# A ring of 32 slabs: TensorE's straight-line main work becomes an engine loop

## The chip, the core and the metric

The kernel runs on one core of a Trainium2 chip. The metric is device time in microseconds (us) of one execution; the kernel before takes 213.32 us (median of three runs). The engines are TensorE (PE; its weight loads are a row of their own, PEld), VectorE (DVE), ScalarE (ACT), GpSimd (POOL) and SyncE (SP). Sixteen DMA engines move data between HBM and the on-chip memories.

## What is computed

A recommender head over a batch of 2048. Three multi-hot inputs (25 genres, 2186 directors, 8030 actors) are averaged embeddings, a rate index is a lookup, and the four results of 64 numbers go through one linear layer:

```python
def _multihot_emb(idx_int, W):
    x = idx_int.astype(jnp.float32)
    emb = jnp.einsum('bv,ev->be', x, W)
    return emb / jnp.sum(x, axis=1, keepdims=True)
feats = jnp.concatenate((emb_rate[rate_idx], genre_emb, director_emb, actors_emb), axis=1)
return jnp.einsum('bf,ef->be', feats, W_lin) + b_lin
```

The multi-hot entries are int32 and 0 or 1 in practice. The kernel must also be right for other values: it looks whether any entry is larger and has a slow path ("wide") for that case, which isn't run here.

## The kernel before

**The stream.** All multi-hot columns are laid out as 80 chunks of 128 entries (17 of directors, one mixed, 62 of actors) for each of 16 blocks of 128 batch rows. Forty chunks of a block are a slab: 32 slabs, two to a block. GpSimd's queue brings them, cast to bf16, into a ring of 8 slots of 1280 KB (`load`, L201). Slot n % 8 is reloaded when TensorE has used slab n (`used`, or `act_mm` after a block's second slab) and VectorE has looked at it (`checked`). The last two slabs come in pieces: slab 30 in two halves (`next_landed`), slab 31 in five parts (`last_landed`, `LAST_PARTS`; the final part is four chunks).

**TensorE.** At the start it multiplies the 82 weight slots with the linear layer, in 11 groups of 8 slots, into product banks (L477); ScalarE and VectorE split each product into three bf16 parts (`hi_done`, `rest_done`, `mid_done`, `lo_done`). Then, for each of the 16 blocks, each chunk is the stationary operand of one matmul whose moving operand is that chunk's 193 weight columns (L451, in the helper `mm`): one matmul for the director tail, 17 for directors, two for the mixed chunk and its genres, 63 for actors, 83 in all. Results accumulate in the PSUM banks `dg` and `acts`, two of each in turn. The rates (one-hot times table, L524) are 16 products behind slab 0. All this is written out: 1328 matmuls of the main work one after the other, each wait with its own constant.

**VectorE** ORs every slab into `seen` (L369), and takes a block's sums out of the banks (`add_dirgen`, `add_act`). **SyncE** loads the weights, stores blocks 0 to 14 in one transfer and block 15 in another (L178), and at the end reads the verdict of the look (`wide`), as TensorE and VectorE do.

Of the kernel before, what the change touches and what calls it, by code (L numbers as in the profile page):

```python
# [14 lines left out]
P = 128  # L15
E = 64
RATES, GENRES, DIRECTORS, ACTORS = 6, 25, 2186, 8030
BATCH = 2048
NB = 16
# [11 lines left out]
UPPER = P // 2  # L31
CHUNKS = DIR_CHUNKS + 1 + ACT_CHUNKS
SLAB = 40
# [14 lines left out]
GROUP = 8  # L48
# [16 lines left out]
def rec_head(nc, x_stream, x_dirtail, w_pairs, small, out):  # L65
    with ExitStack() as ctx:  # L66
# [6 lines left out]
        def sem(name):  # L73
            return ctx.enter_context(nc.semaphore(name))
# [48 lines left out]
        def slots(region):  # L123
            return region[:, :, :].rearrange("p t (a e) -> p (t a) e", e=E)

        product_banks = [spare[0], spare[1], rates_ps[:, 0:GROUP, :], rates_ps[:, GROUP:2 * GROUP, :],
                         slots(acts[1]), slots(dg[1]), slots(acts[0]), slots(dg[0])]

        HOT_BANKS = 4
        hot_banks = [b[0:HOTS, :, :].rearrange("p a e -> p (a e)") for b in product_banks[4:]]  # L130

        landed = [sem(f"x_landed_{r}") for r in range(RING)]
        next_landed = [sem(f"x_next_to_last_landed_{h}") for h in range(2)]
        last_landed = [sem(f"x_last_landed_{i}") for i in range(len(LAST_PARTS))]
        w_landed = [sem(f"w_landed_{i}") for i in range(2)]
# [30 lines left out]
        def _(sp):  # L166
# [6 lines left out]

            rows = out.rearrange("(p b) e -> p b e", b=NB)
            for i, (lo, hi) in enumerate(((0, NB - 1), (NB - 1, NB))):
                sp.wait_ge(dg_merged, 2 * hi)
                sp.wait_ge(act_merged, hi)
                sp.dma_start(rows[:, lo:hi], out_sb[:, lo:hi, :]).then_inc(out_done[i], 16)  # L178
# [49 lines left out]
        def _(act):  # L228
# [17 lines left out]
            for i, (lo, hi) in enumerate(GROUPS):  # L246
                act.wait_ge(product_mm, i + 1)
                nc.scalar.copy(w_parts[:, lo:hi, 0:E], product_banks[i % 8][:, 0:hi - lo, :]).then_inc(hi_done, 1)  # L248
                if i >= 1:
                    group_mid(i - 1)  # L250
# [28 lines left out]
        def _(dve):  # L279
# [37 lines left out]
            for i, (lo, hi) in enumerate(GROUPS):  # L317
                dve.wait_ge(hi_done, i + 1)
                if i >= 2:
                    dve.wait_ge(lo_done, i - 1)  # L320
                nc.vector.tensor_tensor(w_rest[:, i % 2, 0:hi - lo, :], product_banks[i % 8][:, 0:hi - lo, :], w_parts[:, lo:hi, 0:E],  # L321
                                        ALU.subtract).then_inc(rest_done, 1)
                if i >= 1:
                    group_lo(i - 1)
# [12 lines left out]
            def add_dirgen(q):  # L337
                dve.wait_ge(dg_mm, q + 1)
                if q:
                    dve.wait_ge(dg_merged, 2 * q)  # L340
                summed_up(dg[q % 2], slice(0, 2), inv_dg[:, :, :], sums_dg[:, :, :], dg_inverted, dg_summed)
                dve.wait_ge(dg_inverted, q + 1)
                dve.wait_ge(dg_summed, q + 1)
                if q == 0:
                    dve.wait_ge(rate_ready, 1)
                nc.vector.scalar_tensor_tensor(out_sb[:, q, :], sums_dg[:, 0, :], inv_dg[:, 0, :], rate_terms[:, q, :],  # L346
                                               ALU.mult, ALU.add).then_inc(dg_merged, 1)
                dve.wait_ge(dg_merged, 2 * q + 1)
                nc.vector.scalar_tensor_tensor(out_sb[:, q, :], sums_dg[:, 1, :], inv_dg[:, 1, :], out_sb[:, q, :],  # L349
                                               ALU.mult, ALU.add).then_inc(dg_merged, 1)  # L350

            def add_act(q):
                dve.wait_ge(act_mm, q + 1)
                if q:
                    dve.wait_ge(act_merged, q)
                summed_up(acts[q % 2], slice(0, 1), inv_act[:, :], sums_act[:, :, :], act_inverted, act_summed)
                dve.wait_ge(act_inverted, q + 1)
                dve.wait_ge(act_summed, q + 1)
                dve.wait_ge(dg_merged, 2 * q + 2)
                nc.vector.scalar_tensor_tensor(out_sb[:, q, :], sums_act[:, 0, :], inv_act[:, :], out_sb[:, q, :],  # L360
                                               ALU.mult, ALU.add).then_inc(act_merged, 1)
# [21 lines left out]
            for h in range(2):  # L383
                dve.wait_ge(next_landed[h], 16)
                if h:
# [21 lines left out]
            for i in range(2):  # L407
                dve.wait_ge(parts_step, i + 2)
                nc.vector.tensor_tensor(gathered, gathered, words(2, i), ALU.bitwise_or).then_inc(parts_step, 1)
            dve.wait_ge(last_landed[4], 16)  # L410
            dve.wait_ge(parts_step, 4)
# [34 lines left out]
        def _(pe):  # L446
            pe.sem_inc(wide_used, 1)


# [15 lines left out]
            for i, (lo, hi) in enumerate(GROUPS):  # L465
                if i >= 8:
                    pe.wait_ge(rest_done, i - 7)
                if i == 0:
                    pe.wait_ge(table_ready, 1)
                if i >= 4:  # L470
                    pe.wait_ge(onehot_ready, min(i - 3, HOT_BANKS))
                for pair in range(lo // 2, hi // 2):
                    if pair == W_FIRST:
                        pe.wait_ge(w_landed[1], 16)
                    at = 2 * pair - lo
                    block_of = DIR_DIR if pair < W_FIRST else ACT_GEN if pair == PAIRS - 1 else ACT_ACT
                    last = nc.tensor.matmul(product_banks[i % 8][:, at:at + 2, :].rearrange("p s e -> p (s e)"), w32[:, pair, :],  # L477
                                            lin_block[:, block_of, :], start=True, stop=True)
                last.then_inc(product_mm, 1)

            pe.wait_ge(tail_landed, 16)
            pe.wait_ge(constants, 2)
            for q in range(NB):
                dg_q, acts_q = dg[q % 2], acts[q % 2]
                if q == 0:
                    pe.wait_ge(rest_done, 8)
                    pe.wait_ge(lo_done, 1)
                elif q >= 2:
                    pe.wait_ge(dg_merged, 2 * q - 2)
                mm(dg_q, 0, tail_bf[:, q * P:(q + 1) * P], W_DIRTAIL, True, rows=slice(0, 1))  # L490
                for s in range(SLABS):
                    n = q * SLABS + s
                    slot = n % RING
                    for j in range(SLAB):
                        c = s * SLAB + j
                        entries = ring[:, slot, j * P:(j + 1) * P]
                        if n == TOTAL - 1:
                            for i, (lo, hi) in enumerate(LAST_PARTS):
                                if lo == j:
                                    pe.wait_ge(last_landed[i], 16)  # L500
                        elif n == TOTAL - 2:
                            if j % HALF == 0:
                                pe.wait_ge(next_landed[j // HALF], 16)
                        elif j == 0:
                            pe.wait_ge(landed[slot], 16 * (n // RING) + 16)
                        if q == 0 and (c == 0 or (c + W_STREAM) % GROUP == 0):
                            pe.wait_ge(lo_done, (c + W_STREAM) // GROUP + 1)
                        if c < SHARED:
                            mm(dg_q, 0, entries, c + W_STREAM)
                        elif c == SHARED:  # L510
                            if q == 0:
                                pe.wait_ge(lo_done, len(GROUPS))
                            mm(dg_q, 0, ring[UPPER:P, slot, j * P:(j + 1) * P], W_DIRTAIL, rows=slice(UPPER, P))
                            mm(dg_q, 1, entries, W_GENRE).then_inc(dg_mm, 1)
                            if q >= 2:
                                pe.wait_ge(act_merged, q - 1)
                            mm(acts_q, 0, entries, c + W_STREAM, True)
                        else:
                            last = mm(acts_q, 0, entries, c + W_STREAM)
                    last.then_inc(act_mm if s == SLABS - 1 else used, 1)  # L520
                    if n == 0:
                        pe.wait_ge(onehot_ready, HOT_BANKS)
                        for t in range(NB):
                            last = nc.tensor.matmul(rates_ps[:, t, :], onehot[:, t * P:(t + 1) * P], rate_table, start=True, stop=True)  # L524
                        last.then_inc(rate_mm, 1)

# [90 lines left out]
```

## Time and profile before

| | |
|---|---|
| three runs, median (lowest, highest) | 213.32 us (213.25, 213.32) |
| the profiled execution | 213.27 us |
| its span | 211.48 us |
| TensorE busy | 157.2 us, 74% |
| VectorE busy | 139.5 us, 66% |
| ScalarE, GpSimd busy | 20.5 and 20.6 us, 10% each |
| read from HBM, written | 86.76 MB, 0.52 MB |

The span is what the profiler saw from the first to the last instruction; 1.79 us of the profiled execution lie around it. Busy shares are averages over the span.

### The profile page before, as it was taken

The numbers are of one execution on the slowest core, as the hardware profiler recorded it, in microseconds if no ns is written. First come the engines' busy times: TensorE is split into PE (matmuls) and PEld (weight loads), VectorE is DVE, ScalarE is ACT, GpSimd is POOL, SyncE is SP. The second block draws the span as 40 slices with busy tenths as digits, with TensorE's granted clock in tenths as the row PEclk, the third lists the DMA queues.
The fourth block names the chain that finished last, engine by engine and source line by source line (L and its number), as shares of the span: only waits on it lengthen the run. The fifth ranks groups of instructions, "written<-read, shape, count | busy, mean of one in ns | idle before, by whom it ended". The sixth has DMA issues, their size and how long they took to land.

```text
span 211.5 us, 3443 instructions
## 1 busy us (share of the span) xinstructions
PE 157.2 (74%) x1484; PEld 137.6 (65%) x1484; DVE 139.5 (66%) x198; ACT 20.5 (10%) x38; POOL 20.6 (10%) x43
## 2 busy tenths in 40 slices
PE   0789679999996856597655856778584777858974
PEld 0469569999994845586654745667483666748862
DVE  1608995899996737485673737576472857647994
ACT  2158730000000000000000000000000000000043
POOL 7200001100100000001000000000114000000000
PEclk9999978799997899969998899969889996997998
DMA  6999999999999999999999999999999999999990
GB/s 193 304 322 217 216 217 213 216 215 213 216 217 216 217 217 218 215 213 217 218 217 213 218 217 211 217 214 215 217 217 218 217 217 211 218 217 207 211 233 19
DMA packets 6094, 45.54 MB, mean 215 GB/s; under 512 B 832, under 2 KB 1216, under 8 KB 2112
## 3 DMA queue, kind: packets, MB, share of 16 engines
q0 software_dynamic: 5360, 41.95, 94.7%
q1 hardware_dynamic: 720, 3.39, 4.2%
q8 instruction: 11, 0.18, 0.3%
q14 instruction: 3, 0.02, 0.0%
HBM read 86.76 MB, written 0.52 MB: 413 GB/s over the span
## 4 chain that ended last, share of the span: by engine, by line
DMA 63%; PE 3%; DVE 2%; POOL 1%; issue 1%; ACT 0%; ACTq 0%; DVEq 0%; POOLq 0%
DMA ring<-x_stream 63%; PE acts L451 3%; DVE seen L369 1%; POOL ring L224 1%; ACT junk L261 0%; DVE sums_dg L334 0%; DVE seen L412 0%; DVE out_sb L346 0%; DVE sums_act L334 0%; PE products L529 0%; DVE inv_dg L333 0%; DVE wide L415 0%; ACTq L66 0%; DVE out_sb L360 0%; DVE out_sb L349 0%
## 5 line engine op out<-in xcount | busy, mean ns | idle before, releaser
L369 DVE TENSOR_TENSOR seen<-seen,ring 128x2560 uint32<-128x2560 uint32 x30 | 84.7, 2825 | 49.4 <-DMA ring<-x_stream 49.0
L451 PE MATMUL acts<-w_parts,ring 128*128 128x193 bf16 x1008 | 96.3, 254 | 15.5 <-DMA ring<-x_stream 15.5
L451 PEld LDWEIGHTS acts<-w_parts,ring 128*128 128x128 bf16 x1008 | 89.3, 101 | 20.2 <-DMA ring<-x_stream 19.4
L451 PE MATMUL dirgen<-w_parts,ring 128*128 128x193 bf16 (+1 forms) x304 | 40.5, 290 | 26.7 <-DMA ring<-x_stream 25.5
L451 PEld LDWEIGHTS dirgen<-w_parts,ring 128*128 128x128 bf16 (+1 forms) x304 | 30.8, 112 | 35.7 <-DMA ring<-x_stream 27.3
L201 POOL DMA_DIRECT2D ring<-x_stream x30 | 16.0, 545 | 132.1 <-PE acts L451 96.4
L261 ACT ACTIVATE junk<-ring,minus_one 128x1536 bf16<-128x1536 uint16 (+1 forms) x2 | 2.3, 1148 | 166.1 <-DMA ring<-x_stream 166.1
L334 DVE TENSOR_REDUCE sums_dg<-dirgen 128x128 f32<-128x384 f32 x16 | 8.6, 537 | 0.0
L346 DVE SCALAR_TENSOR_TENSOR out_sb<-sums_dg,inv_dg,rate_terms 128x64 f32<-128x64 f32 x16 | 4.5, 284 | 4.6 <-ACT rate_terms L254 3.0
L312 DVE TENSOR_TENSOR w_parts<-w_rest,w_parts 128x512 bf16<-128x512 f32 (+1 forms) x11 | 7.0, 646 | 0.1
L244 ACT CAST w_parts<-w_rest 128x512 bf16<-128x512 f32 (+1 forms) x11 | 6.5, 591 | 2.9 <-DVE w_rest L321 2.7
L321 DVE TENSOR_TENSOR w_rest<-products,w_parts 128x512 f32<-128x512 f32 x4 | 2.7, 689 | 6.2 <-ACT w_parts L248 6.0
L360 DVE SCALAR_TENSOR_TENSOR out_sb<-sums_act,inv_act,out_sb 128x64 f32<-128x64 f32 x16 | 4.6, 285 | 1.8 <-issue 0.4
L451 PE MATMUL dirgen<-w_parts,tail_bf 1*128 1x193 bf16 x16 | 4.1, 256 | 2.1 <-DVE w_rest L321 2.1
L334 DVE TENSOR_REDUCE sums_act<-acts 128x64 f32<-128x192 f32 x16 | 5.4, 338 | 0.0
L349 DVE SCALAR_TENSOR_TENSOR out_sb<-sums_dg,inv_dg,out_sb 128x64 f32<-128x64 f32 x16 | 4.6, 285 | 0.7 <-DVE out_sb L346 0.2
L460 PE MATMUL acts<-identity,hots 128*7 128x128 f32 x16 | 3.8, 414 | 1.2 <-DVE hots L300 1.2
L451 PEld LDWEIGHTS dirgen<-w_parts,tail_bf 1*128 1x128 bf16 x16 | 1.5, 91 | 4.6 <-issue 4.6
L455 PE MATMUL products<-small_sb 64*6 64x64 f32 x2 | 0.4, 290 | 5.2 <-DMA small_sb<-small 5.2
L524 PE MATMUL rates<-small_sb,onehot 7*128 7x64 f32 x32 | 4.0, 281 | 0.0
L477 PE MATMUL products<-lin_block,w 128*128 128x128 f32 x32 | 4.0, 278 | 0.0
L524 PEld LDWEIGHTS rates<-small_sb,onehot 7*128 7x128 f32 x32 | 3.8, 194 | 0.2 <-issue 0.2
(61 smaller groups left out, 66.7 us busy)
## 6 DMA issues: line engine op xcount, KB each, us to landing
ring<-x_stream POOLq DMA_DIRECT2D x30, 1280.0 KB, 43.2
w<-w_pairs SPq DMA_DIRECT2D x1, 2048.0 KB, 14.5
ring<-x_stream POOLq DMA_DIRECT2D x2, 640.0 KB, 41.9
ring<-x_stream POOLq DMA_DIRECT2D x2, 384.0 KB, 42.1
w<-w_pairs SPq DMA_DIRECT2D x1, 576.0 KB, 3.9
out<-out_sb SPq DMA_DIRECT2D x1, 480.0 KB, 6.1
ring<-x_stream POOLq DMA_DIRECT2D x1, 256.0 KB, 44.1
ring<-x_stream POOLq DMA_DIRECT2D x2, 128.0 KB, 44.9
```

The lines of the kernel that those rows point to most:

```text
L201: nc.gpsimd.dma_start(ring[:, n % RING, :], x_stream[n]).then_inc(landed[n % RING], 16)
L244: nc.scalar.copy(w_parts[:, lo:hi, E:2 * E], w_rest[:, i % 2, 0:hi - lo, :]).then_inc(mid_done, 1)
L312: nc.vector.tensor_tensor(w_parts[:, lo:hi, 2 * E:3 * E], w_rest[:, i % 2, 0:hi - lo, :], w_parts[:, lo:hi, E:2 * E], ALU.subtract).then_i ...
L334: nc.vector.tensor_reduce(sums, region[:, tiles, 0:3 * E].rearrange("p t (k e) -> p t e k", k=3), AX_X, ALU.add).then_inc(summed, 1)
L346: nc.vector.scalar_tensor_tensor(out_sb[:, q, :], sums_dg[:, 0, :], inv_dg[:, 0, :], rate_terms[:, q, :], ALU.mult, ALU.add).then_inc(dg_m ...
L349: nc.vector.scalar_tensor_tensor(out_sb[:, q, :], sums_dg[:, 1, :], inv_dg[:, 1, :], out_sb[:, q, :], ALU.mult, ALU.add).then_inc(dg_merge ...
L360: nc.vector.scalar_tensor_tensor(out_sb[:, q, :], sums_act[:, 0, :], inv_act[:, :], out_sb[:, q, :], ALU.mult, ALU.add).then_inc(act_merge ...
L369: nc.vector.tensor_tensor(seen[:, :], seen[:, :], ring[:, n % RING, :].bitcast(U32), ALU.bitwise_or).then_inc(checked, 1)
L451: return nc.tensor.matmul(region[:, t, 0:MOVING], entries, w_parts[rows, slot, 0:MOVING], start=start, stop=False, skip_group_check=True)
L460: last = nc.tensor.matmul(hot_banks[q // HOT_BANKS][:, at * P:(at + 1) * P], hots[:, q, :], identity[:, :], start=True, stop=True)
L477: last = nc.tensor.matmul(product_banks[i % 8][:, at:at + 2, :].rearrange("p s e -> p (s e)"), w32[:, pair, :], lin_block[:, block_of, :], ...
L524: last = nc.tensor.matmul(rates_ps[:, t, :], onehot[:, t * P:(t + 1) * P], rate_table, start=True, stop=True)
```

## The change

The four rounds of the ring (8 slabs, 4 blocks each) become the four passes of a loop that runs on TensorE itself (`pe.Fori`). Its body is the straight-line code of one round. For that, every wait of a round must have the same form in every round:

- waits that grew with the block compare with a value that is worked out from the loop's counter; where the first blocks had no wait, the counters `dg_merged` and `act_merged` start at 4 and 2, so that the wait is there and passes;
- slots 6 and 7 hold slabs that come whole in rounds 0 to 2 and in pieces in round 3. SyncE waits for the right semaphore and passes it on as one count (`begin`); parts 1 to 3 of the last slab pass through SyncE too (`parts_in`, which start at 4). The second half of slab 30 and the last part of slab 31 now count on the slot's own semaphore, which TensorE waits for directly;
- the rates' product leaves slab 0 and moves between the weight products, ahead of the wait for the second weight load. Their tensor is therefore no product bank any more: six product tensors remain of seven, and a group's bank is used again after six groups, not eight.

```diff
+        product_banks = [spare[0], spare[1], slots(acts[1]), slots(dg[1]), slots(acts[0]), slots(dg[0])]
+        BANKS = len(product_banks)
+        next_landed = [sem("x_half_landed"), landed[RING - 2]]
+        last_landed = [sem(f"x_part_landed_{i}") for i in range(len(LAST_PARTS) - 1)] + [landed[RING - 1]]
+        begin = [sem(f"slot_may_begin_{i}") for i in range(2)]
+        ROUNDS = TOTAL // RING
+        ROUND_BLOCKS = RING // SLABS
+        parts_in = {i: sem(f"part_in_{i}") for i in range(1, len(LAST_PARTS) - 1)}
+        PART_AHEAD, DG_AHEAD, ACT_AHEAD = ROUNDS, 4, 2
...
+            for i in range(ROUNDS - 1):
+                for slot in range(2):
+                    sp.wait_ge(landed[RING - 2 + slot], 16 * i + 16)
+                    sp.sem_inc(begin[slot], 1)
+            sp.wait_ge(next_landed[0], 16)
+            sp.sem_inc(begin[0], 1)
             for i, (lo, hi) in enumerate(((0, NB - 1), (NB - 1, NB))):
-                sp.wait_ge(dg_merged, 2 * hi)
-                sp.wait_ge(act_merged, hi)
+                if i == 1:
+                    sp.wait_ge(last_landed[0], 16)
+                    sp.sem_inc(begin[1], 1)
+                    for part in parts_in:
+                        sp.wait_ge(last_landed[part], 16)
+                        sp.sem_inc(parts_in[part], 1)
+                sp.wait_ge(dg_merged, DG_AHEAD + 2 * hi)
+                sp.wait_ge(act_merged, ACT_AHEAD + hi)
...
+            pe.sem_inc(dg_merged, DG_AHEAD)
+            pe.sem_inc(act_merged, ACT_AHEAD)
+            for part in parts_in.values():
+                pe.sem_inc(part, PART_AHEAD)
...
+                if i >= BANKS:
+                    pe.wait_ge(rest_done, i - BANKS + 1)
+                if i >= 2:
+                    pe.wait_ge(onehot_ready, min(i - 1, HOT_BANKS))
                 for pair in range(lo // 2, hi // 2):
                     if pair == W_FIRST:
+                        pe.wait_ge(onehot_ready, HOT_BANKS)
+                        for t in range(NB):
+                            last = nc.tensor.matmul(rates_ps[:, t, :], ...)
+                        last.then_inc(rate_mm, 1)
                         pe.wait_ge(w_landed[1], 16)
...
+            with pe.Fori(0, ROUNDS) as i:
+                for b in range(ROUND_BLOCKS):
+                    q = i * ROUND_BLOCKS + b
+                    dg_q, acts_q = dg[b % 2], acts[b % 2]
+                    if b == 0:
+                        pe.wait_ge(rest_done, BANKS)
+                        pe.wait_ge(lo_done, 1)
+                    pe.wait_ge(dg_merged, DG_AHEAD - 2 + 2 * q)
+                    mm(dg_q, 0, tail_bf[:, bass.ds(q * P, P)], W_DIRTAIL, True, rows=slice(0, 1))
+                    for s in range(SLABS):
+                        slot = b * SLABS + s
+                        for j in range(SLAB):
+                            c = s * SLAB + j
+                            entries = ring[:, slot, j * P:(j + 1) * P]
+                            if j == 0 and slot >= RING - 2:
+                                pe.wait_ge(begin[slot - (RING - 2)], i + 1)
+                            if slot < RING - 2 and j == 0 or slot == RING - 2 and j == HALF or slot == RING - 1 and j == LAST_PARTS[-1][0]:
+                                pe.wait_ge(landed[slot], 16 * i + 16)
+                            if slot == RING - 1:
+                                for part in parts_in:
+                                    if LAST_PARTS[part][0] == j:
+                                        pe.wait_ge(parts_in[part], i + 2)
+                            if b == 0 and (c == 0 or (c + W_STREAM) % GROUP == 0):
+                                pe.wait_ge(lo_done, (c + W_STREAM) // GROUP + 1)
+                            if c < SHARED:
+                                mm(dg_q, 0, entries, c + W_STREAM)
+                            elif c == SHARED:
...
+                                pe.wait_ge(act_merged, ACT_AHEAD - 1 + q)
+                                mm(acts_q, 0, entries, c + W_STREAM, True)
+                            else:
+                                last = mm(acts_q, 0, entries, c + W_STREAM)
+                        last.then_inc(act_mm if s == SLABS - 1 else used, 1)
```

Elsewhere VectorE's waits on `dg_merged` and `act_merged` grow by the same 4 and 2, and its waits for the second half of slab 30 and the last part of slab 31 by three whole rounds (64 in place of 16).

## Rows read from the trace of the kernel before

**Rows 1.** The chain of waits in order of time: start us, us, what

```profile
64.55 43.70 DMA ring<-x_stream
108.25 0.05 issue
108.30 3.59 PE acts L451 x40
111.89 0.28 issue
112.17 44.77 DMA ring<-x_stream
```

**Rows 2.** DMA issues: target, queue, count, KB each, median us to landing

```profile
ring<-x_stream POOLq DMA_DIRECT2D x30, 1280.0 KB, 43.2
...
small_sb<-small SPq DMA_DIRECT2D x1, 172.5 KB, 3.9
```

**Rows 3.** VectorE's look at slabs 8 to 29: start us, us, [idle before]

```profile
65.71 2.83 DVE L369 TENSOR_TENSOR seen<-seen,ring 128x2560 uint32<-128x2560 uint32 x1 [1.70 <-DMA ring<-x_stream]
...
150.90 2.83 DVE L369 TENSOR_TENSOR seen<-seen,ring 128x2560 uint32<-128x2560 uint32 x1 [3.19 <-DMA ring<-x_stream]
156.97 2.83 DVE L369 TENSOR_TENSOR seen<-seen,ring 128x2560 uint32<-128x2560 uint32 x1 [1.30 <-DMA ring<-x_stream]
163.71 2.82 DVE L369 TENSOR_TENSOR seen<-seen,ring 128x2560 uint32<-128x2560 uint32 x1 [3.91 <-DMA ring<-x_stream]
...
175.84 2.83 DVE L369 TENSOR_TENSOR seen<-seen,ring 128x2560 uint32<-128x2560 uint32 x1 [3.23 <-DMA ring<-x_stream]
182.25 2.82 DVE L369 TENSOR_TENSOR seen<-seen,ring 128x2560 uint32<-128x2560 uint32 x1 [1.54 <-DMA ring<-x_stream]
...
194.31 2.83 DVE L369 TENSOR_TENSOR seen<-seen,ring 128x2560 uint32<-128x2560 uint32 x1 [1.30 <-DMA ring<-x_stream]
```

**Rows 4.** DMA queues over the span: packets, MB, share of 16 engines

```profile
q0 software_dynamic: 5360, 41.95, 94.7%
...
q8 instruction: 11, 0.18, 0.3%
```

**Rows 5.** The same for 155 to 165 us, the instruction queue

```profile
q8 instruction: 1, 0.02, 0.6%
```

**Rows 6.** The same for 178 to 184 us

```profile
q8 instruction: 1, 0.02, 0.9%
```

**Rows 7.** The same for 195 to 200 us

```profile
q8 instruction: 1, 0.02, 1.2%
```

**Rows 8.** Groups of TensorE's main matmuls: count, then busy us and mean ns

```profile
L451 PE MATMUL acts<-w_parts,ring 128*128 128x193 bf16 x1008 | 96.3, 254 | 15.5 <-DMA ring<-x_stream 15.5
L451 PE MATMUL dirgen<-w_parts,ring 128*128 128x193 bf16 (+1 forms) x304 | 40.5, 290 | 26.7 <-DMA ring<-x_stream 25.5
...
L451 PE MATMUL dirgen<-w_parts,tail_bf 1*128 1x193 bf16 x16 | 4.1, 256 | 2.1 <-DVE w_rest L321 2.1
```

**Rows 9.** Busy time, share of the span and instructions of each engine

```profile
PE 157.2 (74%) x1484; PEld 137.6 (65%) x1484; DVE 139.5 (66%) x198; ACT 20.5 (10%) x38; POOL 20.6 (10%) x43
```

**Rows 10.** Timeline of the end: start us, us, engine, line

```profile
200.99 8.79 SPq L178 DMA_DIRECT2D out<-out_sb  x2
...
202.31 0.97 PEld L451 LDWEIGHTS acts<-w_parts,ring 128*128 128x128 bf16 x12 [0.20 <-DMA ring<-x_stream]
...
207.32 0.51 PE L451 MATMUL acts<-w_parts,ring 128*128 128x193 bf16 x4 [0.41 <-DMA ring<-x_stream]
...
208.00 0.51 PE L451 MATMUL acts<-w_parts,ring 128*128 128x193 bf16 x4 [0.17 <-DMA ring<-x_stream]
...
209.31 0.19 PE L529 MATMUL products<-ones_f,worst 128*1 128x1 f32 x2 [0.57 <-ACT junk L261]
```

**Rows 11.** Timeline of the start

```profile
32.46 4.01 PE L524 MATMUL rates<-small_sb,onehot 7*128 7x64 f32 x32
...
34.67 0.54 POOL L201 DMA_DIRECT2D ring<-x_stream  x1 [28.24 <-DVE seen L369]
```

More of the change, by code:

```diff
@@ L124, in slots @@
             return region[:, :, :].rearrange("p t (a e) -> p (t a) e", e=E)
-        product_banks = [spare[0], spare[1], rates_ps[:, 0:GROUP, :], rates_ps[:, GROUP:2 * GROUP, :],
-                         slots(acts[1]), slots(dg[1]), slots(acts[0]), slots(dg[0])]
+        product_banks = [spare[0], spare[1], slots(acts[1]), slots(dg[1]), slots(acts[0]), slots(dg[0])]
+        BANKS = len(product_banks)
         HOT_BANKS = 4
-        hot_banks = [b[0:HOTS, :, :].rearrange("p a e -> p (a e)") for b in product_banks[4:]]
+        hot_banks = [b[0:HOTS, :, :].rearrange("p a e -> p (a e)") for b in product_banks[2:]]
         landed = [sem(f"x_landed_{r}") for r in range(RING)]
-        next_landed = [sem(f"x_next_to_last_landed_{h}") for h in range(2)]
-        last_landed = [sem(f"x_last_landed_{i}") for i in range(len(LAST_PARTS))]
+        next_landed = [sem("x_half_landed"), landed[RING - 2]]
[5 more added lines that the diff above has]
+        PART_AHEAD, DG_AHEAD, ACT_AHEAD = ROUNDS, 4, 2
         w_landed = [sem(f"w_landed_{i}") for i in range(2)]
@@ L247, in _ @@
                 act.wait_ge(product_mm, i + 1)
-                nc.scalar.copy(w_parts[:, lo:hi, 0:E], product_banks[i % 8][:, 0:hi - lo, :]).then_inc(hi_done, 1)
+                nc.scalar.copy(w_parts[:, lo:hi, 0:E], product_banks[i % BANKS][:, 0:hi - lo, :]).then_inc(hi_done, 1)
                 if i >= 1:
@@ L320, in _ @@
                     dve.wait_ge(lo_done, i - 1)
-                nc.vector.tensor_tensor(w_rest[:, i % 2, 0:hi - lo, :], product_banks[i % 8][:, 0:hi - lo, :], w_parts[:, lo:hi, 0:E],
+                nc.vector.tensor_tensor(w_rest[:, i % 2, 0:hi - lo, :], product_banks[i % BANKS][:, 0:hi - lo, :], w_parts[:, lo:hi, 0:E],
                                         ALU.subtract).then_inc(rest_done, 1)
@@ L339, in add_dirgen @@
                 if q:
-                    dve.wait_ge(dg_merged, 2 * q)
+                    dve.wait_ge(dg_merged, DG_AHEAD + 2 * q)
                 summed_up(dg[q % 2], slice(0, 2), inv_dg[:, :, :], sums_dg[:, :, :], dg_inverted, dg_summed)
@@ L347, in add_dirgen @@
                                                ALU.mult, ALU.add).then_inc(dg_merged, 1)
-                dve.wait_ge(dg_merged, 2 * q + 1)
+                dve.wait_ge(dg_merged, DG_AHEAD + 2 * q + 1)
                 nc.vector.scalar_tensor_tensor(out_sb[:, q, :], sums_dg[:, 1, :], inv_dg[:, 1, :], out_sb[:, q, :],
@@ L354, in add_act @@
                 if q:
-                    dve.wait_ge(act_merged, q)
+                    dve.wait_ge(act_merged, ACT_AHEAD + q)
                 summed_up(acts[q % 2], slice(0, 1), inv_act[:, :], sums_act[:, :, :], act_inverted, act_summed)
@@ L358, in add_act @@
                 dve.wait_ge(act_summed, q + 1)
-                dve.wait_ge(dg_merged, 2 * q + 2)
+                dve.wait_ge(dg_merged, DG_AHEAD + 2 * q + 2)
                 nc.vector.scalar_tensor_tensor(out_sb[:, q, :], sums_act[:, 0, :], inv_act[:, :], out_sb[:, q, :],
@@ L383, in _ @@
             for h in range(2):
-                dve.wait_ge(next_landed[h], 16)
+                dve.wait_ge(next_landed[h], 16 * ROUNDS if h else 16)
                 if h:
@@ L409, in _ @@
                 nc.vector.tensor_tensor(gathered, gathered, words(2, i), ALU.bitwise_or).then_inc(parts_step, 1)
-            dve.wait_ge(last_landed[4], 16)
+            dve.wait_ge(last_landed[4], 16 * ROUNDS)
             dve.wait_ge(parts_step, 4)
@@ L465, in _ @@
             for i, (lo, hi) in enumerate(GROUPS):
-                if i >= 8:
-                    pe.wait_ge(rest_done, i - 7)
+                if i >= BANKS:
+                    pe.wait_ge(rest_done, i - BANKS + 1)
                 if i == 0:
                     pe.wait_ge(table_ready, 1)
-                if i >= 4:
-                    pe.wait_ge(onehot_ready, min(i - 3, HOT_BANKS))
+                if i >= 2:
+                    pe.wait_ge(onehot_ready, min(i - 1, HOT_BANKS))
                 for pair in range(lo // 2, hi // 2):
                     if pair == W_FIRST:
+                        pe.wait_ge(onehot_ready, HOT_BANKS)
+                        for t in range(NB):
+                            last = nc.tensor.matmul(rates_ps[:, t, :], onehot[:, t * P:(t + 1) * P], rate_table, start=True, stop=True)
+                        last.then_inc(rate_mm, 1)
                         pe.wait_ge(w_landed[1], 16)
@@ L476, in _ @@
                     block_of = DIR_DIR if pair < W_FIRST else ACT_GEN if pair == PAIRS - 1 else ACT_ACT
-                    last = nc.tensor.matmul(product_banks[i % 8][:, at:at + 2, :].rearrange("p s e -> p (s e)"), w32[:, pair, :],
+                    last = nc.tensor.matmul(product_banks[i % BANKS][:, at:at + 2, :].rearrange("p s e -> p (s e)"), w32[:, pair, :],
                                             lin_block[:, block_of, :], start=True, stop=True)
@@ L482, in _ @@
             pe.wait_ge(constants, 2)
[L483 to L525, printed above, removed]
@@ new lines, in _ @@
+            with pe.Fori(0, ROUNDS) as i:
[25 more added lines that the diff above has]
+                            elif c == SHARED:
+                                if b == 0:
+                                    pe.wait_ge(lo_done, len(GROUPS))
+                                mm(dg_q, 0, ring[UPPER:P, slot, j * P:(j + 1) * P], W_DIRTAIL, rows=slice(UPPER, P))
+                                mm(dg_q, 1, entries, W_GENRE).then_inc(dg_mm, 1)
+                                pe.wait_ge(act_merged, ACT_AHEAD - 1 + q)
[3 more added lines that the diff above has]
+                        last.then_inc(act_mm if s == SLABS - 1 else used, 1)
```

## The prediction

> **What bounds the kernel now.** I read the chain of waits first, in order of time. Its long pieces are ring transfers of about 44 us from issue to landing, with one slab of TensorE work (40 matmuls, 3.59 us) between one and the next [rows 1]. That relay looks as if TensorE released the transfers at the last moment. The issues show that it doesn't: a ring transfer takes 43.2 us to land in the median [rows 2], while slabs arrive one every 6.07 us (VectorE's look at slab n starts when it is in: 150.90 to 156.97 [rows 3]). So 43.2 / 6.07 = 7.1 slabs stand in the queue whenever one is issued, and about six of them, 37 us of transfer, are still ahead of it. The stream is fed by a full queue; TensorE is merely the one who hands back a slot. It has 3.59 us of work per 6.07 us [rows 1, 3].
>
> The second thing to see is what shares the DMA engines with the stream. Queue q0 has 94.7% of sixteen engines' span; beside it q8 carries instructions, 11 packets, 0.18 MB, 0.3% [rows 4]. So one packet is 0.003 x 16 x 211.5 / 11 = 0.92 us of one engine. A slab counts as landed when its slowest engine is through, so such a packet can move the landing by most of its time if it meets the engine that is already last, and by nothing if it meets another.
>
> The landings show both. From 65.71 (slab 8) to 150.90 fourteen steps take 85.19 us, 0.21 more than 14 x 6.07. Then 156.97 to 163.71 is 6.74 us, 0.67 too long, and 175.84 to 182.25 is 6.41, 0.34 too long [rows 3]. In each of these two stretches exactly one of q8's packets runs [rows 5, 6]. From 156.97 to 194.31 six steps take 37.34 us against 36.42: 0.92 us lost. A third late packet runs in 195 to 200 us [rows 7], where slabs come in halves and parts and its share can't be read. So the last transfers land about 1 us later than a stream of 6.07 us steps would.
>
> Whose instructions are these? TensorE issues 1008 + 304 + 16 = 1328 matmuls in the main work and as many weight loads [rows 8], of 1484 pairs in all [rows 9]. That is 2968 records for 11 packets, 270 a packet or at most 61 bytes each; the other engines have 475 records together. Nearly all of q8 is TensorE.
>
> **The change part by part.** *The loop.* A round holds 332 matmuls and 332 weight loads: 664 records, 664 / 270 = 2.5 packets, near 3 with its waits and register work. What stays outside is 156 pairs, 312 records, 1.2 packets. If code once fetched is run again from where it lies, the kernel needs about 4 packets, all in the first 65 us, and the last seven go, with the three late ones among them. Bounds on the gain: seven packets spread evenly over sixteen engines are 7 x 0.92 / 16 = 0.40 us; all slips since 65.71, 0.21 + 0.92 = 1.13 us, and as much as the larger slip, 0.67, for the packet near 197 us give 1.8 us. I take the 0.92 us read directly from the two late slips.
>
> The Trainium skill (Runtime: NRT & Kernel Launch, Instruction fetch mechanics) speaks against this: it says that a taken branch whose target is outside the current window of two 16 KiB pages forces a fetch. It gives TensorE room for 128 KiB of instructions in the same section, and by that a body of 664 x 61 bytes, 40 KB, would stay; by the first sentence it would be fetched again each round (the second rival). No row here shows a backward branch.
>
> *The three back edges.* Their price is unknown. Below: nothing. Above: a fetch that waits for a packet under load, for which the nearest rows are the packet's own 0.92 us [rows 4] and the 3.9 us from issue to landing of a 172.5 KB load [rows 2]. Even 3 x 3.9 us falls where TensorE has 2.5 us to spare in each slab, and a slot handed back 4 us late still finds six slabs, 37 us, in the queue. Cost: 0. Without that queue it would be up to 12 us.
>
> *Waits on register values*: two per block and one per slab, some twenty a round, each with some register work; TensorE's 2.5 us per slab covers them, and what queues behind them are matmuls whose data is not there yet. In the last part the value is worked out while part 3 runs. 0.
>
> *Relays.* In every round slots 6 and 7 begin on a word from SyncE; in the last, parts 1 to 3 too. The final part is waited for directly. Before, part 3's matmuls run 207.32 to 207.83 and the final four 208.00 to 208.51 [rows 10]: 0.17 us of slack. A relay is two hops; the one from a landing to TensorE is 0.05, from TensorE's end to GpSimd's issue 0.28 [rows 1]. So 0.1 to 0.56 us, of which 0 to 0.39 reaches the end; I take 0.1 us on the path, near the lower. SyncE's queue: the 480 KB store stands ahead of the word for slot 7; it is issued at 200.99 and the first part is used from 202.31 on [rows 10], so it is out of the way. If act 14's merge came over 1.3 us later, slot 7 would start late.
>
> *Leaving the loop*: the last verdict matmul starts at 209.31, waiting for ScalarE, 0.8 us after the final chunk [rows 10]. A branch that falls through hides there; a fetch of 0.9 to 3.9 us would show 0.1 to 3.1.
>
> *Six banks and the earlier rates.* The rates' 4.01 us of matmuls [rows 11] move from behind slab 0 to ahead of the second half of the weight products: up to 4.0 us later for the split weights and slab 0, and as much for a bank that isn't free yet. GpSimd's next load, at 34.67 [rows 11], goes to 38.7 or 42.7, and slab 8, which it fetches, is only seen at 65.71 [rows 3], behind seven others, so that it begins to move near 65.71 - 6.07 = 59.6. Slack 17 us; cost 0. Initial increments of counters: 0.
>
> Sum against the profiled execution, 213.27 us (span 211.48 and 1.79 around it; the median of the three runs is 213.32): 213.27 - 0.92 + 0.1 = 212.45, so 212.5 us.
>
> **The rivals.**
> *1, forecast: the body stays, packets fall from 11 to 4 or 5.* 212.5, own range 211.9 to 212.9. Chance 0.57.
>
> *2, slower: the body is fetched anew each round.* Then a round takes its 3 packets, one or two for the branch's target and one past the end: 1.2 + 4 x 4.5 = 19. Eight more packets cost 8 x 0.92 / 16 = 0.46 if spread; if each late engine is met once more, one packet's 0.92; at the 0.31 per packet of the last three, 2.5. I take 0.92: 214.2. For it: the trace shows fetching in step with execution, some 270 records a packet, which a short buffer would show too. Against it: TensorE's fetches never stop it in the trace, so it holds at least one packet ahead. It decides against the kernel from about 15 packets on. Chance 0.2.
>
> *3, no change: DMA bound, packets stay about 11 (some refetched), or those that remain meet the last engine as now, or a relay of 0.5 us eats half of it.* 213.3. For it: of the eight packets ahead of 155 us, those after slab 8 moved the landings by 0.2 in all, so most packets are free. Chance 0.2.
>
> *4, slower: the end of the loop needs a fetch.* +0.1 to 3.1 on the verdict, less the gain: 212.6 to 215.6. Chance 0.03.
>
> **Numbers.** 0.2% (0.43 us) is about what a measurement can tell from no change. Faster 0.57, same 0.2, slower 0.23 (rival 2 and most of 4). For 8 in 10 the range takes the forecast from its low side, 211.9, and reaches through rival 3 to the middle of rival 2, 214.3.
>
> **What would show it.** Right: q8 with 4 to 6 packets, none in the last 100 us; ring landings in even steps of 6.07 to the end; the same GB/s. The loop's stalls show as TensorE idle without a release near 64, 112 and 160 us and nothing follows. Wrong: q8 at 11 or more; a landing step that is long where no packet ran (then the slips were not the fetches); a final part whose four matmuls start well after it landed, or a verdict matmul that waits for nothing shown.

## The result and the profile after

The changed kernel takes 212.26 us (median of six runs, 212.13 to 212.36) against 213.32 us for the kernel before on the same chip: a ratio of 0.9949, 95% interval [0.9939, 0.9959], 0.5% faster. Its profiled execution took 212.36 us with a span of 210.6 us, 0.91 us less than the one of before. The forecast was 212.5.

The DMA queues of the kernel after (packets, MB, share of sixteen engines), to be held against [rows 4]:

```profile
q0 software_dynamic: 5360, 41.95, 95.1%
...
q8 instruction: 4, 0.07, 0.1%
```

The stream is the same to the packet; of eleven instruction packets four are left. Between 70 and 200 us the profile has no line for q8 at all. VectorE's look at the slabs in the kernel after (start us, us, idle before), to be held against [rows 3]:

```profile
65.95 2.82 DVE L389 TENSOR_TENSOR seen<-seen,ring 128x2560 uint32<-128x2560 uint32 x1 [1.04 <-DMA ring<-x_stream]
...
150.99 2.83 DVE L389 TENSOR_TENSOR seen<-seen,ring 128x2560 uint32<-128x2560 uint32 x1 [3.28 <-DMA ring<-x_stream]
157.02 2.83 DVE L389 TENSOR_TENSOR seen<-seen,ring 128x2560 uint32<-128x2560 uint32 x1 [1.21 <-DMA ring<-x_stream]
163.10 2.83 DVE L389 TENSOR_TENSOR seen<-seen,ring 128x2560 uint32<-128x2560 uint32 x1 [3.25 <-DMA ring<-x_stream]
...
175.27 2.83 DVE L389 TENSOR_TENSOR seen<-seen,ring 128x2560 uint32<-128x2560 uint32 x1 [3.27 <-DMA ring<-x_stream]
181.30 2.83 DVE L389 TENSOR_TENSOR seen<-seen,ring 128x2560 uint32<-128x2560 uint32 x1 [1.26 <-DMA ring<-x_stream]
...
193.46 2.83 DVE L389 TENSOR_TENSOR seen<-seen,ring 128x2560 uint32<-128x2560 uint32 x1 [1.29 <-DMA ring<-x_stream]
```

At 157 us the two kernels are level (156.97 and 157.02). From there six steps take 36.44 us and no longer 37.34 [rows 3]; the two long steps, into 163.71 and 182.25, are gone. That is 0.90 us, and the end moves with it: the verdict's last matmul starts at 208.40 us and no longer at 209.31. The timeline of the end, after (start us, us, engine, line, idle before), beside [rows 10]:

```profile
200.13 8.75 SPq L198 DMA_DIRECT2D out<-out_sb  x2
...
206.42 0.72 ACT L281 ACTIVATE junk<-ring,minus_one 128x512 bf16<-128x512 uint16 x1 [1.24 <-DMA ring<-x_stream]
206.47 0.28 PEld L475 LDWEIGHTS acts<-w_parts,ring 128*128 128x128 bf16 x4 [0.56 <-SPq L195]
206.48 1.12 PE L475 MATMUL acts<-w_parts,ring 128*128 128x193 bf16 x8 [0.34 <-SPq L195]
...
207.07 0.43 DVE L432 TENSOR_TENSOR seen<-seen,ring 128x256 uint32<-128x256 uint32 x1 [0.82 <-DMA ring<-x_stream]
207.09 0.28 PEld L475 LDWEIGHTS acts<-w_parts,ring 128*128 128x128 bf16 x4 [0.33 <-DMA ring<-x_stream]
...
208.40 0.19 PE L552 MATMUL products<-ones_f,worst 128*1 128x1 f32 x2 [0.57 <-ACT junk L281]
```

ScalarE sees part 3 by itself at 206.42; TensorE, through SyncE's relay, starts on it at 206.48. The last part is in at 207.07 and TensorE loads its first weights at 207.09; before, it started at 208.00 [rows 10]. The verdict's last matmul follows 1.3 us later in both.

### The profile page after: what moved, and what is told of

It is laid out like the page before. It is cut to its first block, busy times and chain, and to the rows that moved or that the text cites. A ratio compares the mean times of both kernels' runs of the same rounds, so it can differ in the third digit from the quotient of the medians.

```text
span 210.6 us, 3540 instructions
## 1 busy us (share of the span) xinstructions
PE 157.0 (75%) x1484; PEld 139.2 (66%) x1484; DVE 139.4 (66%) x198; ACT 20.4 (10%) x38; POOL 20.6 (10%) x43
## 4 chain that ended last, share of the span: by engine, by line
DMA 63%; PE 4%; DVE 2%; POOL 1%; issue 1%; ACT 0%; ACTq 0%; SPq 0%; DVEq 0%; POOLq 0%
DMA ring<-x_stream 63%; PE acts L475 3%; DVE seen L389 1%; POOL ring L244 1%; ACT junk L281 0%; DVE sums_dg L354 0%; DVE seen L432 0%; DVE out_sb L366 0%; DVE sums_act L354 0%; PE products L552 0%; DVE inv_dg L353 0%; DVE wide L435 0%; ACTq L66 0%; DVE out_sb L380 0%; SPq L186 0%
## 5 line engine op out<-in xcount | busy, mean ns | idle before, releaser
L475 PE MATMUL acts<-w_parts,ring 128*128 128x193 bf16 x1008 | 98.1, 257 | 19.2 <-DMA ring<-x_stream 16.1
L475 PEld LDWEIGHTS acts<-w_parts,ring 128*128 128x128 bf16 x1008 | 91.0, 102 | 24.0 <-DMA ring<-x_stream 18.7
L475 PE MATMUL dirgen<-w_parts,ring 128*128 128x193 bf16 (+1 forms) x304 | 36.1, 268 | 25.4 <-DMA ring<-x_stream 17.3
L475 PEld LDWEIGHTS dirgen<-w_parts,ring 128*128 128x128 bf16 (+1 forms) x304 | 27.9, 104 | 33.1 <-DMA ring<-x_stream 18.8
L341 DVE TENSOR_TENSOR w_rest<-acts,w_parts 128x512 f32<-128x512 f32 (+1 forms) x4 | 2.4, 592 | 4.6 <-ACT w_parts L268 4.4
L505 PE MATMUL acts<-lin_block,w 128*128 128x128 f32 x26 | 5.4, 360 | 0.0
L505 PEld LDWEIGHTS acts<-lin_block,w 128*128 128x128 f32 x26 | 4.8, 266 | 0.1
L505 PE MATMUL dirgen<-lin_block,w 128*128 128x128 f32 x24 | 4.5, 350 | 0.0
L505 PEld LDWEIGHTS dirgen<-lin_block,w 128*128 128x128 f32 x24 | 4.3, 270 | 0.0
```

The costliest lines, as they stand in the source:

```text
L475: return nc.tensor.matmul(region[:, t, 0:MOVING], entries, w_parts[rows, slot, 0:MOVING], start=start, stop=False, skip_group_check=True)
L505: last = nc.tensor.matmul(product_banks[i % BANKS][:, at:at + 2, :].rearrange("p s e -> p (s e)"), w32[:, pair, :], lin_block[:, block_of, ...
```

## The experiments

The theory: TensorE's instruction packets (transfers of 16 KB of its code, the rows of q8) share the DMA engines with the stream, and those that fall on an engine that is already behind move the end. The main rival: the gain comes from one of the other edits (rates earlier, six banks, relays). Each ratio is against the kernel before on the same chip.

**Everything but the loop.**

```diff
-            with pe.Fori(0, ROUNDS) as i:
+            for i in range(ROUNDS):
```

> Every edit of the change but the loop: relays, counters, six banks, earlier rates, with the four rounds written out for TensorE. Theory (TensorE's instruction packets delay the slowest DMA engine): q8 back at 11 packets, long landing steps again near 160 and 180 us, 213.2 to 213.4 us, same as before. Rival (the other edits give the gain: earlier rates, other banks, waits): 212.2 to 212.4 with q8 at 11.

Measured 213.29 us, ratio 1.0005 [0.9996, 1.0014]: no change. Its instruction queue, and the looks at the slabs:

```profile
q8 instruction: 11, 0.18, 0.3%
```

```profile
156.76 2.83 DVE L389 TENSOR_TENSOR seen<-seen,ring 128x2560 uint32<-128x2560 uint32 x1 [1.27 <-DMA ring<-x_stream]
163.62 2.83 DVE L389 TENSOR_TENSOR seen<-seen,ring 128x2560 uint32<-128x2560 uint32 x1 [4.03 <-DMA ring<-x_stream]
...
175.76 2.82 DVE L389 TENSOR_TENSOR seen<-seen,ring 128x2560 uint32<-128x2560 uint32 x1 [3.23 <-DMA ring<-x_stream]
182.11 2.82 DVE L389 TENSOR_TENSOR seen<-seen,ring 128x2560 uint32<-128x2560 uint32 x1 [1.48 <-DMA ring<-x_stream]
...
194.25 2.83 DVE L389 TENSOR_TENSOR seen<-seen,ring 128x2560 uint32<-128x2560 uint32 x1 [1.30 <-DMA ring<-x_stream]
```

Eleven packets are back, and with them the long steps: 6.86 and 6.35 us, and 37.49 us for the six steps. The gain needs the loop; relays, counters, banks and the earlier rates together cost or save no more than the interval leaves, about 0.3 us.

**A loop body twice as long.**

```diff
-            with pe.Fori(0, ROUNDS) as i:
-                for b in range(ROUND_BLOCKS):
+            with pe.Fori(0, ROUNDS // 2) as two:
+                for half in range(2):
+                    i = two * 2 + half
+                    for b in range(ROUND_BLOCKS):
```

> Two rounds written out in a loop of two passes: a body of 1328 matmul and weight-load records, twice as long. Theory, if the body still stays where it lies: 6 to 8 packets, none after about 115 us, no long landing step late, 212.2 to 212.6. If a taken branch over more than two packets' worth of code fetches again: 11 or more packets, 213.2 or over. Rival that each packet costs alike (1.06 us for 7 packets, 0.15 each): 212.6 to 212.8.

Measured 212.08 us, ratio 0.9945 [0.993, 0.996], with six packets in the span:

```profile
q8 instruction: 6, 0.10, 0.2%
```

The body, 1328 matmul and weight-load records and by estimate some hundred others, is over five packets long at the prediction's 270 records a packet. The sixth packet runs at 99.6 us, none follows until 210 us, and the second pass begins near 112 us: the body is run a second time from where it lies. Two more packets than the changed kernel add nothing that shows; at a like price for each, 0.15 us, they would add 0.30, a ratio of 0.9963, just outside the interval.

**More code, first try: semaphore increments on TensorE**, written out in the kernel before, and inside the loop of the changed kernel.

```diff
                         entries = ring[:, slot, j * P:(j + 1) * P]
+                        if j < 32:
+                            pe.sem_inc(filler, 1)
+                            pe.sem_inc(filler, 1)
```

> The kernel before with 64 filler increments of an unused semaphore per slab on TensorE, 2048 more records. Theory: about 19 packets; 0.5 to 1.2 us slower than before, 213.8 to 214.5, with more long landing steps, if TensorE's work per slab stays under 6.07 us. Rival (packets cost nothing): 213.3. If the fillers take over 38 ns each, TensorE itself becomes the bound, and time goes to 220 or more; the next kernel tells.

> The changed kernel with the same 64 fillers per slab, run 2048 times but written 512 times. Theory: 6 to 7 packets, all in the first 70 us, 212.2 to 212.5, no loss against the changed kernel. Rival (fillers, not their fetching, cost): slower by as much as the kernel before is by its fillers.

Measured 353.99 and 357.34 us: the fillers made TensorE the bound in both (busy 92 and 93% of the span, the stream's share down to 60%), so the two say nothing of the packets' price. They do count them, 19 written out and 6 in the loop. In the loop, weight loads with two fillers between them stand 0.30 us apart:

```profile
101.46 0.10 PEld L476 LDWEIGHTS acts<-w_parts,ring 128*128 128x128 bf16 x1 [0.19 <-issue]
101.76 0.10 PEld L476 LDWEIGHTS acts<-w_parts,ring 128*128 128x128 bf16 x1 [0.20 <-issue]
102.06 0.10 PEld L476 LDWEIGHTS acts<-w_parts,ring 128*128 128x128 bf16 x1 [0.20 <-issue]
```

**Second try: tiny matmuls**, in the kernel before, in the loop, and in a body of two rounds, which then holds some 2390 records.

```diff
                         entries = ring[:, slot, j * P:(j + 1) * P]
+                        if j >= 25:
+                            for _ in range(2):
+                                one = w_parts[:, W_STREAM, ONES:ONES + 1]
+                                nc.tensor.matmul(spare[1][0:1, 7, 0:1], one, one, start=True, stop=True, ...)
```

> The kernel before with 30 tiny matmuls (one weight column, one moving column, into an unused corner of a bank) behind the later chunks of each slab: 1920 more records of TensorE, written out. Theory: 18 to 19 instruction packets, several engines delayed a third time, 213.6 to 214.4 us, as long as TensorE stays under 6.07 us a slab. Rival (the packets cost nothing and the gain came with the loop in another way): 213.3.

> The changed kernel with the same 30 tiny matmuls per slab inside its loop: as many run, a quarter are written. Theory: 6 packets, all before 80 us, 212.1 to 212.5, no slower than the changed kernel. Rival (the tiny matmuls cost, not their fetching): slower than the changed kernel by as much as the kernel before is slowed by its own.

> Two passes over a body of two rounds with the tiny matmuls: some 2390 records, 9.3 packets of 256 records. If the loop's code stays only while it fits in eight packets (128 KiB): the second pass fetches again, 15 to 20 packets, 213.3 to 214.4. If more stays: 10 or 11 packets, all in the first half, 212.2 to 213.0. A stall at the back edge near 112 us should not show in the time in either case.

Measured 301.76, 299.07 and 302.64 us: again TensorE became the bound (busy 95 to 96%). None of the expected times allowed for that, only the first named it as a condition, and the times are no evidence. The counts are: 19 packets written out, 6 in the loop of one round, 21 in the loop of two rounds. So the longest body is fetched again, and its back edge (the jump from the body's end to its start) shows what that looks like on TensorE:

```profile
q8 instruction: 21, 0.34, 0.4%
```

```profile
163.69 0.34 PE L475 MATMUL acts<-w_parts,ring 128*128 128x193 bf16 x1
167.08 0.34 PE L475 MATMUL dirgen<-w_parts,tail_bf 1*128 1x193 bf16 x1 [3.05 <-issue]
```

3.05 us in which nothing that the profile shows was waited for, and three packets of q8 between 160 and 176 us. In the changed kernel the second back edge looks like this:

```profile
108.77 3.31 PE L475 MATMUL acts<-w_parts,ring 128*128 128x193 bf16 x37
112.01 0.25 PE L475 MATMUL dirgen<-w_parts,tail_bf 1*128 1x193 bf16 x1
```

No gap at all: the next round's first matmul follows the last one of the round before. The same holds at the other two back edges, near 64 and 161 us.

**Another engine's code.** ScalarE waits from about 34 to 201 us. Here it runs 1200 increments of an unused semaphore meanwhile, in the changed kernel; once written out, once as a loop.

```diff
+            for _ in range(1200):                     # written out
+                act.sem_inc(filler, 1)
+            with act.Fori(0, 30) as _:                # or: as a loop
+                for _ in range(40):
+                    act.sem_inc(filler, 1)
             act.wait_ge(constants, 1)
             act.wait_ge(last_landed[0], 16)
```

> The changed kernel with 1200 filler increments of an unused semaphore written out on ScalarE, which otherwise waits from about 38 to 201 us. TensorE's code is unchanged. Theory (any engine's instruction packets delay a DMA engine, and the slowest one sets the end): some 9 or 10 more packets of 8 KB on the other instruction queue; at half the price of a 16 KB packet, 4 to 5 us slower if they all meet one DMA engine, 0 to 1 us if they are spread. Rival (only TensorE's own code matters): 212.3.

> The control to the written-out fillers on ScalarE: the same 1200 increments, as 30 passes of a loop of 40. Theory (fetching, not executing, is what costs): one or two packets more than the changed kernel has, 212.1 to 212.4. Rival (the increments themselves, or a busy ScalarE, cost): 213.7 to 214.0, as when they are written out.

Written out: 213.91 us, ratio 1.0033 [1.0022, 1.0045], that is 0.8% above the changed kernel's 0.9949. As a loop: 212.23 us, 0.994 [0.9925, 0.9955], the changed kernel's own. TensorE's four packets are the same in both; the other instruction queue, q14, has 13 packets of 8 KB in the span in the one and 4 in the other:

```profile
q14 instruction: 13, 0.11, 0.1%
```

```profile
q14 instruction: 4, 0.03, 0.0%
```

The looks at the slabs with the written-out fillers:

```profile
77.92 2.82 DVE L392 TENSOR_TENSOR seen<-seen,ring 128x2560 uint32<-128x2560 uint32 x1 [3.40 <-DMA ring<-x_stream]
84.31 2.83 DVE L392 TENSOR_TENSOR seen<-seen,ring 128x2560 uint32<-128x2560 uint32 x1 [1.61 <-DMA ring<-x_stream]
90.38 2.83 DVE L392 TENSOR_TENSOR seen<-seen,ring 128x2560 uint32<-128x2560 uint32 x1 [3.25 <-DMA ring<-x_stream]
96.78 2.82 DVE L392 TENSOR_TENSOR seen<-seen,ring 128x2560 uint32<-128x2560 uint32 x1 [1.59 <-DMA ring<-x_stream]
103.16 2.83 DVE L392 TENSOR_TENSOR seen<-seen,ring 128x2560 uint32<-128x2560 uint32 x1 [3.56 <-DMA ring<-x_stream]
109.23 2.83 DVE L392 TENSOR_TENSOR seen<-seen,ring 128x2560 uint32<-128x2560 uint32 x1 [1.30 <-DMA ring<-x_stream]
115.62 2.82 DVE L392 TENSOR_TENSOR seen<-seen,ring 128x2560 uint32<-128x2560 uint32 x1 [3.56 <-DMA ring<-x_stream]
122.01 2.83 DVE L392 TENSOR_TENSOR seen<-seen,ring 128x2560 uint32<-128x2560 uint32 x1 [1.61 <-DMA ring<-x_stream]
```

Five steps of 6.38 to 6.40 us and two of 6.07: a long step adds 0.32 us, which is the whole length of such a packet's record (0.322 us), and none of it is given back. The time fell between the two that were expected (4 to 5 us if all packets met one engine, under 1 us if they were spread); the engines below show why.

**Which packets cost.** Six packets late in time, or nine early ones?

```diff
+            def one_round(i): ...                     # the loop's body
+            with pe.Fori(0, ROUNDS - 1) as i:         # the last round written out
+                one_round(i)
+            one_round(ROUNDS - 1)
...
+            one_round(0)                              # or: the first two written out
+            one_round(1)
+            with pe.Fori(2, ROUNDS) as i:
+                one_round(i)
```

> Three rounds in the loop, the fourth written out behind it: about 7 packets, three of them after 160 us, as late as the three of the kernel before. If a packet costs where it meets an engine that an earlier packet has already delayed, and the first eight meet eight different ones: no long landing step after 160 us, 212.1 to 212.4. If late packets cost because they are late: about 0.9 us, 213.1 to 213.3. If each costs alike (1.06 us for 7): 0.4, 212.7.

> Two rounds written out, then a loop of two passes over a third copy: about 9 packets, the last near 120 us. If the ninth meets the engine that the first one delayed: one long landing step of up to 0.9 us near its time and 212.3 to 213.1; none of the packets after the eighth missing, nothing late. If only packets after 155 us cost: 212.1 to 212.4. If each costs alike: 5 x 0.15, 213.0.

With the last round written out: 212.4 us, 0.9947 [0.9934, 0.9961], six packets:

```profile
q8 instruction: 6, 0.10, 0.2%
```

The fifth runs between 175 and 181 us, the sixth between 195 and 200, as late as the costly ones of before:

```profile
174.97 2.82 DVE L389 TENSOR_TENSOR seen<-seen,ring 128x2560 uint32<-128x2560 uint32 x1 [3.26 <-DMA ring<-x_stream]
181.26 2.82 DVE L389 TENSOR_TENSOR seen<-seen,ring 128x2560 uint32<-128x2560 uint32 x1 [1.51 <-DMA ring<-x_stream]
187.25 2.83 DVE L389 TENSOR_TENSOR seen<-seen,ring 128x2560 uint32<-128x2560 uint32 x1 [3.17 <-DMA ring<-x_stream]
193.32 2.82 DVE L389 TENSOR_TENSOR seen<-seen,ring 128x2560 uint32<-128x2560 uint32 x1 [1.30 <-DMA ring<-x_stream]
```

One step of 6.29 us, followed by one of 5.99, which together are 0.15 us over two of 6.07; slab 29 is seen at 193.32, 0.14 us ahead of the changed kernel. Being late is not what costs.

With the first two written out: 213.42 us, 0.9993 [0.9984, 1.0002], nine packets. All of the gain is lost, and it is lost in one place:

```profile
q8 instruction: 9, 0.15, 0.3%
```

```profile
150.86 2.83 DVE L389 TENSOR_TENSOR seen<-seen,ring 128x2560 uint32<-128x2560 uint32 x1 [3.21 <-DMA ring<-x_stream]
158.61 2.83 DVE L389 TENSOR_TENSOR seen<-seen,ring 128x2560 uint32<-128x2560 uint32 x1 [2.98 <-DMA ring<-x_stream]
164.07 2.83 DVE L389 TENSOR_TENSOR seen<-seen,ring 128x2560 uint32<-128x2560 uint32 x1 [2.63 <-DMA ring<-x_stream]
...
194.46 2.83 DVE L389 TENSOR_TENSOR seen<-seen,ring 128x2560 uint32<-128x2560 uint32 x1 [1.34 <-DMA ring<-x_stream]
```

Two steps of together 13.21 us for 12.14 in the stretch of the ninth packet, which is the one that q8 shows between 150 and 160 us; afterwards steps are even again, and slab 29 is seen 1.00 us later than in the changed kernel. The ninth came near 156 us and not near 120 as expected: the loop's body is a third copy of the round, and it is fetched as its first pass, from 112 to 160 us, goes along. Its price was expected at up to 0.9 us.

**Which engine a packet meets.** The counts alone would allow that the ninth packet met the slowest engine by chance. The DMA records in the kept traces decide it. They don't name an engine, but each slab leaves sixteen records of 4 bytes behind its data, and their offsets from the first of the sixteen stay the same, mostly to 0.01 us, from slab to slab where no instruction packet runs. They are read here as one from each engine, so that the last offset is how far the slowest engine is behind the fastest. Each packet of TensorE makes one offset about 1.1 us longer. In the kernel before, the first eight packets move eight different offsets, each of them under 0.6 us until then. The ninth moves the one that the first had moved, from 1.22 to 2.31 us, and the tenth moves one of the two that the second and the fifth had brought to 1.46, to 2.55; with the first two rounds written out, the ninth again moves the first one's. The lengths of the packets' records repeat in the same way: 0.894, 0.893, 0.948, 0.945, 0.936, 0.974, 0.974, 0.962, then 0.893, 0.892, 0.948 us. So TensorE's packets go round eight engines. The last offset, in us:

| kernel | no packet yet | after the first | before the ninth, or after the last | after the ninth |
|---|---|---|---|---|
| before | 0.56 | 1.22 | 1.69 | 2.31 |
| changed (4 packets) | 0.59 | 1.56 | 1.70 | |
| two rounds in the body (6) | 0.37 | 1.30 | 1.52 | |
| last round written out (6) | 0.73 | 1.21 | 1.67 | |
| first two written out (9) | 0.49 | 1.59 | 1.61 | 2.70 |

Four, six and eight packets thus hold the last landing back by nearly the same 0.9 to 1.2 us, and the ninth adds 0.6 or 1.1 us to that, and with it the long steps. The first eight aren't free: the first alone adds 0.5 to 1.1 us, the others up to the eighth together at most 0.5. Whether a kernel without any would be about 1.1 us shorter than the changed one, no run shows.

ScalarE's written-out packets, from the one at 47 us on, all move one and the same offset, in nine steps from 0.25 to 3.14 us. Until it became the last one, near 74 us, they cost nothing; after that each costs its 0.32 us. So they do meet one engine, and what the expectation had wrong for that case was the price, half of a TensorE packet's, and that the first ones are hidden.

## Why the prediction held

*The bound.* Right: a full queue, landings in even steps, TensorE only handing back slots. The loop's code changes nothing in the stream but the packets beside it.

*Packets 11 to 4, the last one ahead of 65 us.* Four; none between 70 and 200 us.

*The term of 0.92 us.* The steps from 157 us on gave 0.90 (37.34 to 36.44), and the profiled executions differ by 0.91. The mechanism was right as well, with one correction: a packet needn't meet the engine that is last. The ninth met one that stood at 1.22 us while the last stood at 1.69, and by its 1.09 us carried it past that to 2.31, so that the landing moved by 0.62. That the third late packet, near 197 us, was put at nothing was luck: the prediction gave it up to 0.67 us and no reason for zero. Worked out from the offsets, an estimate, it would bring the third packet's engine from 1.50 to about 2.6 us, hardly past the 2.55 that was last already. The lower bound, packets spread evenly at 0.40 us for seven, is refuted by the first two rounds written out: five packets more than the changed kernel would cost 0.29 us by it, and cost about 0.94 (ratios 0.9993 and 0.9949).

*The relays' 0.1 us.* This term was too large. TensorE starts on part 3 0.06 us after ScalarE sees it land (206.42 and 206.48), inside the 0.17 us of slack, and the final part starts 0.02 us after its landing in both kernels. So the relays add nothing to the end that the trace shows, and most of the step from the forecast of 212.45 to the 212.36 us of the profiled execution is that.

*The back edges, costed at nothing.* Right in the sum, and there isn't even a stall to hide: I had named idle time of TensorE near 64, 112 and 160 us as a sign, and there is none. It is the body of 2390 records that has it, 3.05 us, inside the bound of 0.9 to 3.9 us.

*The start.* GpSimd's next load went from 34.67 to 38.47 us, at the nearer of the two bounds, 38.7; slab 8 is seen at 65.95 against 65.71, and nothing of it shows in the time.

*The rival of fetching anew each round.* It doesn't happen here, and does in a body of some 2390 records: a body of over five packets was run twice and fetched once. The Trainium skill's sentence on a window of two 16 KiB pages (Runtime: NRT & Kernel Launch, Instruction fetch mechanics) doesn't hold for TensorE in this case. The 128 KiB that the same section of the Trainium skill gives TensorE agrees with both bodies: by an estimate at its 256 instructions to 16 KiB, the one that stays is some 1430 records or 5.6 packets of the eight that fit, and the one that doesn't is 9.3.

## What to carry to other kernels

Where the DMA engines are the bound, written-out code is traffic too: count the instruction packets and look in the landings for steps that are longer than the steady one. A loop whose body stays takes packets away, here at no cost. What that is worth isn't the number of packets but how far it brings back the slowest DMA engine: here packets five to eight cost at most 0.2 us together, and the ninth up to 1.1. An idle engine's written-out code counts as well as the busy one's.

## What was not expected of the hardware

- A semaphore increment on TensorE between weight loads cost about 0.1 us (two of them, 0.20 us of idle time in front of a weight load, in a stretch with a granted clock of 0.50, the 1.2 GHz level), and 64 of them in a slab made TensorE the bound.
- A matmul of one column by one column cost TensorE about as much: in the body of two rounds a chunk with two of them took 0.31 us and 26 matmuls without took 2.39 us, 0.09 each (granted clock 1.00 in both). Thirty in a slab took the kernel before from 213 to 302 us.
- TensorE's 16 KB packets went round eight DMA engines, so that the second to eighth together added at most 0.5 us to the last landing and the ninth 0.6 to 1.1 us. ScalarE's 8 KB packets met one engine and added up, 0.32 us each once that engine was the last. Why the two differ, no run shows.
